# A retention, attention and expert pipeline: from a loop of sixteen slots with a tail to a loop of twenty slots

### Which function is being tuned?

```python
xn = _layernorm(x)
# retention s: 16 heads, keys of 8, values of 16, decaying causal mask, per-head normalisation, silu gate
qk = jnp.einsum('bhsd,bhtd->bhst', qr, kr) * mask
qk = qk / jnp.clip(jnp.abs(qk.sum(-1, keepdims=True)), 1.0, None)
out = normalise(jnp.einsum('bhst,bhtd->bhsd', qk, vr))
s = (silu(g) * out) @ Wo + bo
# block g: attention of 16 heads of 8, then 8 experts (top 2) and a shared one, hidden width 256
h = rmsnorm(xn, norm1_w)
attn = softmax(einsum('bshd,bthd->bhst', h @ wq, h @ wk) * scale)
X = xn + einsum('bhst,bthd->bshd', attn, h @ wv) @ wo
h2 = rmsnorm(X, norm2_w)
combine = top-2 softmax weights of softmax(h2 @ router_w)
g = silu(X + swiglu(h2, shared) + sum_e combine_e * swiglu(h2, expert_e))
x = x + s * g
```

### What does the change do?

The loop has 20 slots, and the part behind it is gone: each of its steps has a slot and a place in it. Retention and row maxima of batch i take slots 0 to 15. Attention scores of the same batch start 8 slots later, in slots 8 to 19, and the last four run in slots 0 to 3 of the next iteration. The 18 expert units of batch i-1 start in slot 9 and end in slot 6 of the next iteration. The front of batch i+1 (transposes, projections, rotary terms, states) is in slots 16 to 19; context, residual, second norm and router of batch i-1 are in slots 5 to 11. The maxima are transposed, sent to DRAM and slotted back after each group of four heads, into `aqp` itself; the copies `aqx` and `akx` and their DMAs go. The slotted queries and keys are loaded by group. Some tiles that shared memory get their own, and X1 is copied into Y (`keep_residual`). The sums of retention and attention share a PSUM bank in five groups per iteration instead of four.

The core of the diff (the programs of ACT and POOL are rearranged in the same manner):

```diff
-NEXT = 6
-U0 = UNITS - H
+K = 20
+LAG = 8
+CS = 9
...
+def moe_plan():
+    uses = []
     for u in range(UNITS):
-        uses += [(f"ga{u}", 6), (f"up{u}", 7 if u < U0 else 6)]
-    uses += [("moe", 7), ("mo", 6)]
+        uses += [(f"ga{u}", 6), (f"up{u}", 6)]
+    return uses + [("moe", 7), ("mo", 6)]
...
-        squares = rot[:, 0, 0:NT * HG * DV].rearrange("p (c m v) -> p c m v", c=NT, m=HG)
-        xn_b = arena[:, 4 * S:5 * S].rearrange("p (i d) -> p i d", i=NT)
+        squares = sb("squares", [P, NT, HG, DV])
+        xn_b = sb("xn_b", [P, NT, D])
         gn = sb("gn", [P, 6, NT * H])
         s_out = sb("s_out", [P, NT, D])
         mx = sb("mx", [P, NT, H])
-        m_hi = sb("m_hi", [P, NT, H], F32R)
-        m2 = sb("m2", [P, NT, 2, H])
+        m_hi = sb("m_hi", [P, G, NT, HG], F32R)
+        m2 = sb("m2", [P, G, NT, 2, HG])
         rows_T = sb("rows_T", [2 * SLOT, S])
-        mTs = rows_T[0:2 * H, :].bitcast(F32R)
...
-            def slot_qk(b):
+            def spill_qk(b, first=False):
 
                 for k, (parts, dst) in enumerate((((aq_hi, aq_hi, aq_lo), d_aq), ((ak_hi, ak_lo, ak_hi), d_ak))):
-                    sp.wait_ge(*bank_read(("aq", "ak")[k], b))
+                    sp.wait_ge(*bank_read(("aq", "ak")[k], b - 1))
+                    if k == 0 and not first:
+                        for g in range(2, G):
+                            sp.wait_ge(*slot_a[g].count(b - 1, slot_a[g].per))
                     for n, part in enumerate(parts):
                         sp.dma_start(dst[:, n, :, :], part[:].bitcast(F32)).then_inc(spilled_a.sem, 16)
-                sp.wait_ge(*x_copied.before(b))
-                sp.wait_ge(*spilled_a.count(b, 96))
+
+            def slot_group(b, g):
+
                 for src, dst in ((d_aq, aqp), (d_ak, akp)):
                     for m in range(HG):
-                        sp.dma_start(dst[SLOT * m:SLOT * m + ROWS, :, :].bitcast(F32),
-                                     src.rearrange("(g m) k d s -> m (k d) g s", m=HG)[m]).then_inc(slot_a.sem, 16)
+                        sp.dma_start(dst[SLOT * m:SLOT * m + ROWS, g, :].bitcast(F32),
+                                     src[g * HG + m].rearrange("k d s -> (k d) s")).then_inc(slot_a[g].sem, 16)
+
+            def slot_maxima(b, g):
+
+                sp.wait_ge(*bank_read(f"mT{g}", b))
+                sp.dma_start(d_m[g], rows_T[0:2 * HG, :]).then_inc(m_spilled.sem, 16)
+                sp.wait_ge(*m_spilled.count(b, 16 * (g + 1)))
+                for m in range(HG):
+                    sp.dma_start(aqp[SLOT * m + ROWS:SLOT * m + MROWS, g, :].bitcast(F32),
+                                 d_m[g].rearrange("(a m) s -> m a s", m=HG)[m]).then_inc(m_slotted[g].sem, 16)
...
+                if A:
+                    if Bs:
+                        sp.wait_ge(*bank_full("sc11_1", b))
+                    slot_group(i, 2)
                 if Bs:
-                    sp.wait_ge(*bank_read("sp", b))
-                    sp.dma_start(s_to, s_out[:].rearrange(flat)).then_inc(s_spilled.sem, 16)
+                    sp.wait_ge(*xn_spilled.count(b, 16))
+                    sp.dma_start(xn_b[:], xn_from).then_inc(xn_b_ld.sem, 16)
                 if C:
                     sp.wait_ge(*Yv.before(c))
                     sp.dma_start(x_res[:], x_again).then_inc(x_res_ld.sem, 16)
+                    sp.wait_ge(*s_spilled.count(c, 16))
+                    sp.dma_start(s_res[:], s_from).then_inc(s_res_ld.sem, 16)
                 if A:
-
                     if Bs:
-                        sp.wait_ge(*bank_full("sc331", b))
-                    sp.wait_ge(*slot_a.count(i, slot_a.per))
-                    sp.dma_start(aqx[:].bitcast(F32), aqp[:].bitcast(F32)).then_inc(x_copied.sem, 16)
-                    sp.dma_start(akx[:].bitcast(F32), akp[:].bitcast(F32)).then_inc(x_copied.sem, 16)
+                        sp.wait_ge(*bank_full("sc15_1", i))
+                    slot_group(i, 3)
+                    slot_maxima(i, 0)
                 if Bs:
-                    sp.wait_ge(*bank_full(f"OU{G - 1}", i))
-                    sp.wait_ge(*xn_spilled.count(b, 16))
-                    sp.dma_start(xn_b, xn_from).then_inc(xn_b_ld.sem, 16)
-                if C:
-                    sp.wait_ge(*bank_full("moe", c))
-                    sp.wait_ge(*s_spilled.count(c, 16))
-                    sp.dma_start(s_res, s_from).then_inc(s_res_ld.sem, 16)
+                    sp.wait_ge(*bank_read("sp", i))
+                    sp.dma_start(s_to, s_out[:].rearrange(flat)).then_inc(s_spilled.sem, 16)
                 if A:
-                    sp.wait_ge(*bank_read("mT", i))
-                    sp.dma_start(d_m, rows_T[0:2 * H, :]).then_inc(m_spilled.sem, 16)
-                    sp.wait_ge(*x_copied.count(i, 32))
-                    sp.wait_ge(*m_spilled.count(i, 16))
-                    for m in range(HG):
-                        sp.dma_start(aqx[SLOT * m + ROWS:SLOT * m + MROWS, :, :].bitcast(F32),
-                                     d_m.rearrange("(a g m) s -> m a g s", a=2, m=HG)[m]).then_inc(m_slotted.sem, 16)
+                    slot_maxima(i, 1)
                 if C:
                     sp.wait_ge(*Yv.count(c, 3))
                     sp.dma_start(out_to, Y[:]).then_inc(stored.sem, 16)
-                if A and not last:
-                    slot_qk(i + 1)
                 if Bs:
-                    sp.wait_ge(*bank_read("wT", b))
+                    sp.wait_ge(*bank_read("wT", i))
                     if C:
                         for k in range(WB):
                             sp.wait_ge(*w_bcast[k].count(c, w_bcast[k].per))
                     sp.dma_start(d_w, wTs).then_inc(w_spilled.sem, 16)
-
-            slot_qk(0)
+                if A:
+                    slot_maxima(i, 2)
+                    slot_maxima(i, 3)
+                if ahead:
+                    spill_qk(i + 1)
+                    sp.wait_ge(*bank_full("sc3_1", i))
+                    sp.wait_ge(*spilled_a.count(i + 1, 96))
+                    slot_group(i + 1, 0)
+                    sp.wait_ge(*bank_full("sc7_1", i))
+                    slot_group(i + 1, 1)
+
+            spill_qk(0, first=True)
+            sp.wait_ge(spilled_a.sem, 96)
+            slot_group(0, 0)
+            slot_group(0, 1)
             iterations(sp, iteration)
...
+            def att_pv(t, b, m, joined):
+
+                g, j = divmod(m, NT)
+                use, ends = {0: ("OU3", t), 1: ("OU4", t), 2: ("OU0", b + 1), 3: ("OU1", t)}[g]
                 if j == 0:
-                    pe.wait_ge(*bank_free(f"OU{g}", b + 1))
-                pe.wait_ge(*bank_read(f"sc{g}{j}1", b))
-                for m in range(HG):
-                    ins_ = mm(bankof(f"OU{g}")[SLOT * m:SLOT * m + OU, :], vt[:, j, g * HG + m, :],
-                              PT[:, (j % 2) * HG + m, :], start=(j == 0), stop=(j == NT - 1), skip_group_check=True)
+                    pe.wait_ge(*bank_free(use, ends))
+                    if g == 0:
...
+                for s in range(K):
+                    early = s < NT
+                    scores = Bs if early else A and s >= LAG
+                    m, of = (s + H - NT, b) if early else (s - LAG, i)
+                    unit, units = unit_at(s), (b if s >= CS else c)
+                    has_unit = (Bs if s >= CS else C) and unit < UNITS
+                    has_down = (Bs if s >= CS else C) and 0 <= unit - 2 < UNITS
+                    if s == 0:
+                        if Bs:
+                            att_pv(i, b, 11, False)
+                    elif s <= NT:
+                        if Bs:
+                            att_pv(i, b, s + H - NT - 1, A)
+                    elif A and s > LAG:
+                        att_pv(i, i, s - LAG - 1, s <= H)
+                    if s % NT == 1 and (Bs if s == 1 else A or (Bs and s == 5)):
+                        sums_transposed(i, s // NT)
+                    if C and s == CS:
+                        pe.wait_ge(*bank_read("moe", c))
+                        four("mo", c, lambda k: moT[:, k * P:(k + 1) * P])
+                    if s == LAG and A and Bs:
+                        pe.wait_ge(*bank_read("h2T", i))
+                    if scores:
+                        att_scores(i, of, m, 0)
+                    if A and s < H:
+                        if s == 0:
+                            pe.wait_ge(*bank_read(f"st{NT - 2}", i - 1))
+                        if s == 7:
+                            pe.wait_ge(*bank_read("av", i))
+                        if Bs and s == 9:
+                            pe.wait_ge(*bank_read("lg", i))
+                        if Bs and s == 12:
+                            pe.wait_ge(*bank_read("wT", i))
+                        max_scores(i, s, 1)
+                    if has_unit:
+                        gate(units, unit)
+                    if Bs and s == 5:
+                        context_transposed(i)
+                    if Bs and s == 6:
```

(241 more changed lines are left out.)

690 lines of the change are left out of this document (311 added, 379 removed).

### Where does the old version spend its time?

How to read it: one execution, slowest core, us unless ns; L and a number is a source line. 1 busy time by engine, 2 the same in 40 slices (tenths; PEclk the granted TensorE clock), 3 DMA queues, 4 the chain that set the end, 5 groups by cost and what they waited for, 6 DMA issues and landing times.

```text
span 2520.4 us, 42140 instructions
## 1 busy us (share of the span) xinstructions
PE 2191.4 (87%) x14064; PEld 1180.5 (47%) x14064; DVE 1632.7 (65%) x2811; ACT 992.5 (39%) x1573; POOL 769.0 (31%) x756
## 2 busy tenths in 40 slices
PE   3879898998979899897979989797998979898976
PEld 2544454454545454454545445454544545454432
DVE  5645576666767676676767667576776757676233
ACT  1024344353434444343434434344443434443531
POOL 0212233241423324142422414242251424233212
PEclk8565799999999999999999989899998999998989
DMA  6020303113040311304030130403013040401110
GB/s 194 1 65 1 116 19 99 47 57 85 22 125 22 100 42 59 84 22 125 22 112 30 61 85 18 125 22 112 30 61 85 18 125 22 121 21 57 36 36 29
DMA packets 94325, 158.21 MB, mean 63 GB/s; under 512 B 9248, under 2 KB 38688, under 8 KB 90016
## 3 DMA queue, kind: packets, MB, share of 16 engines
q1 hardware_dynamic: 75680, 121.79, 16.4%
q10 hardware_dynamic: 18432, 33.56, 4.4%
HBM read 82.71 MB, written 39.06 MB: 48 GB/s over the span
## 4 chain that ended last, share of the span: by engine, by line
PE 58%; issue 22%; DVE 10%; POOL 5%; ACT 2%; DMA 1%; DVEq 1%; POOLq 0%; SPq 0%; ACTq 0%
PE psum L434 56%; POOL hid L1362 2%; POOL gn L1336 1%; DVE mx L882 1%; PE psum L440 1%; PE psum L575 1%; DVE rsc L843 1%; ACT arena L1152 1%; DVE rot L800 1%; POOL rs L1353 1%; POOL rot L1328 1%; DVE hid L977 1%; DVE arena L922 0%; DVEq L790 0%; DVE hid L983 0%
## 5 line engine op out<-in xcount | busy, mean ns | idle before, releaser
L1152 ACT ACTIVATE arena<-psum 128x1024 f32<-128x1024 f32 x512 | 525.2, 1026 | 891.2 <-PE psum L434 891.2
L882 DVE TENSOR_REDUCE mx<-psum 128x2 f32<-128x1024 f32 x512 | 625.4, 1222 | 274.0 <-PE psum L434 273.1
L1362 POOL TENSOR_TENSOR hid<-hid,wbc 128x512 f32<-128x512 f32 x256 | 340.1, 1328 | 1366.3 <-DVE hid L983 1366.3
L434 PE MATMUL psum<-hid,w_down 128*128 128x512 f32 x576 | 315.9, 635 | 1.3 <-POOL hid L1362 1.3
L434 PEld LDWEIGHTS psum<-qd,krm 32*128 32x128 f32 x2048 | 290.9, 202 | 12.8
L434 PE MATMUL psum<-qd,krm 32*128 32x128 f32 x2048 | 295.0, 287 | 0.0
L977 DVE SCALAR_TENSOR_TENSOR hid<-hid,psum 128x512 f32<-128x512 f32 x288 | 197.2, 685 | 149.7 <-ACT hid L1213 149.7
L434 PE MATMUL psum<-aqx,akx 26*128 26x512 f32 x1024 | 264.1, 512 | 31.5 <-issue 11.8
L434 PEld LDWEIGHTS psum<-aqx,akx 26*128 26x128 f32 x1024 | 97.5, 187 | 404.7 <-issue 355.5
L434 PE MATMUL psum<-arena,vt 128*26 128x512 f32 x2048 | 284.7, 629 | 2.1 <-ACT Os L1160 1.8
L434 PE MATMUL psum<-akp,aqp 24*128 24x512 f32 x1024 | 273.3, 529 | 12.1 <-DVE mx L882 10.9
(11 more groups left out here) (177 smaller groups left out, 2715.1 us busy)
## 6 DMA issues: line engine op xcount, KB each, us to landing
wbc<-d_w ACTq DMA_DIRECT2D x128, 256.0 KB, 3.3
aqx<-aqp SPq DMA_DIRECT2D x16, 1024.0 KB, 4.5
akx<-akp SPq DMA_DIRECT2D x16, 1024.0 KB, 8.6
aqp<-d_aq SPq DMA_DIRECT2D x64, 192.0 KB
akp<-d_ak SPq DMA_DIRECT2D x64, 192.0 KB
d_aq<-aq_hi SPq DMA_DIRECT2D x32, 256.0 KB, 3.0
d_ak<-ak_hi SPq DMA_DIRECT2D x32, 256.0 KB, 3.7
x_in<-in_x SPq DMA_DIRECT2D x16, 256.0 KB, 8.8
```

The costliest lines, as they stand in the source:

```text
L434: return pe.matmul(o, l, r, start=start, stop=stop, **kw)
L882: v.tensor_reduce(mx[:, i, h:h + 2], pair(use), AX_X, ALU.max).then_inc(*read(use))
L1152: a.activation(PT[:, k:k + 2, :], pair(use), ACT.Exp).then_inc(*read(use))
L1362: p.tensor_tensor(t, t, wbc[:, e % WB, :], ALU.mult).then_inc(hidw.sem, 1)
```

### How fast was the old version?

| | before |
|---|---|
| median of 3 runs | 2521.57 us (2505.85 to 2526.05) |
| profiled execution | 2522.12 us, span 2520.4 us |
| PE (TensorE matmul) busy | 2191.4 us, 87% |
| DVE (VectorE) busy | 1632.7 us, 65% |
| ACT (ScalarE) busy | 992.5 us, 39% |
| POOL (GpSimd) busy | 769.0 us, 31% |
| chain that ended last, by engine | PE 58%, issue 22%, DVE 10%, POOL 5% |

### What was predicted before the run?

The prediction took TensorE as the bound in most of the 20 slots: 133 us of work plus some 3 us of chains, 136 instead of 145.8 us a period, saving about 140 us over 14 periods, the ends some 30: 2350 us, 2270 to 2440.

### Faster or slower?

The kernel now needs 15.5% more time.

The change made the kernel slower: 2904.29 us median of 4 runs (2891.22 to 2914.08) against 2513.71 us (2505.05 to 2526.05), a ratio of 1.155 (95% interval 1.147 to 1.162). The profiled execution took 2891.2 us.

A forecast was written before the change was run, and what follows sets the result against it.

The forecast's parts named there:

- the strongest way to the other side: Every slot: short in-order chains between five engines raise it from 6.8 to 7.6 us, kernel about 2580 us; slower 0.08.
- 133 us of TensorE's work in a period: One period: slots' 95 us, at most 35.6 us from the rest, an estimated 3 us of added transposes, if nothing stands.
- VectorE is no bound: VectorE: 101.4 us and some 2 us more a period, far from a bound, though it may pace slots 4 to 7.
- the in-order chains: Second norm (slots 7 and 8) and states (slot 19): waiting there should still cost some 3 us a period.
- The standing of the part without slots: Rest of the old period: TensorE stands 15.2 us behind slotted queries, second norm and router; slot work was to run beside it.
- The rival of the prediction: Every slot: chains between five engines raise it from 6.8 to 7.6 us, a period to 152 us; slower 0.08.
- The ends: Iteration 0 perhaps 50 us longer, iteration 1 some 15 us shorter, the tail about 130 instead of 200 us; together some 30 us.

### Why was the prediction wrong?

The prediction took a period of 136 us (146.4 before, over ten periods), in which TensorE is nearly always the bound, and 2350 us in all. Measured were 175.4 us and 2904 us, where the kernel before took 2514. It also named, as the strongest way to the other side, chains between the engines that stretch every slot to 7.6 us and a period to 152 us.

**The work was sized rightly.** It reckoned 133 us of TensorE's work in a period. At full clock it is 130.6 us (127.4 before), the split maxima and one more set of sums included. VectorE is no bound, with 103 of 175 us busy. The DMAs of the grouped maxima and of the single copy of queries and keys do not show on the path either: none of TensorE's waits in ten periods of the profile is put down to them.

**The step that failed is the sentence that the in-order chains cost "some 3 us" a period.** It named the chains through the second norm (slots 7 and 8) and the states (slot 19), and in these slots TensorE waits 12.0 us a period: 4.6 and 1.8 us for the second norm, 5.6 us in slot 19, there for the rotated queries and keys ahead of the states. Places that it did not name add some 10 us: 3.1 in slots 9 and 10, 1.8 in slot 17, 1.6 in slot 13, and 3.8 at the head of the loop. In all TensorE stands for 24.7 us in a period, 9.6 more than before the change. The steps of the former part without slots now stand in queues between slot work, and there other work is ahead of them. The largest case: in one period GpSimd's sum of the rotated queries had its inputs at 1531.8 us and ended at 1540.1, behind a group norm's scaling and an expert weighting, and TensorE stood for 5.6 us a period. With this one operation moved one slot ahead and nothing else changed, the kernel took 2787 us instead of 2904. With three more places changed (the second norm on GpSimd and VectorE, the last steps of the output on VectorE, the broadcasts of the combine weights on ScalarE) it took 2664 us.

**The standing of the part without slots was also misread.** The prediction took its 15.2 us as waits for the slotted queries, the second norm and the router, which work of the slots would cover. In the period it had read, 8.0 of them are the stop at the head of the loop, for which the profile shows no releaser (62.2 us in ten periods), and none is put down to the slotted queries. That stop stayed, at 3.8 us a period.

**The larger part was not in the sum at all: the clock.** Behind the waits in slots 7 to 10, 13 and 19 and at the head of the loop the granted clock fell to 1.2 GHz in each of ten periods, and the matmuls that followed took about twice as long (2.07 us for two that took 1.02 ahead of the wait). At the low level TensorE was busy for 40.3 us of a period (7.7 before), so some 20 us are lost to it, against 4 before. When the waits of slots 7, 8 and 19 were filled with thirteen useless matmuls, what they wait for and all orders unchanged, the kernel took 2783 us instead of 2904: slot 8 fell from 13.0 to 7.9 us as its clock rose from 0.53 to 1.00. The Trainium skill, "TensorE: Matmul & The Clock Gate", section "HAM oscillation — how this bites in real kernels", describes a loop that waits for a DMA in each pass and restarts at the half clock every time. This trace agrees, though the waits are for other engines: the clock is 0.53 in the slot behind the 4.6 us wait.

**So the main cause of the loss**: of the 29.0 us that a period became longer, 16.2 are half clock behind waits of TensorE, 9.6 are more waiting, and 3.2 are more work. With the four places in the in-order queues of GpSimd, VectorE and ScalarE changed, TensorE stood for 15.8 instead of 24.7 us. With these and four useless matmuls a period in what was left of the second norm's waits, the kernel took 2589 us, so that 315 of the 391 us were given back without a change to the arrangement of the slots. No run here made twenty slots faster than the kernel before.

**The rival of the prediction had the sign but not the form.** It had every slot rise from 6.8 to 7.6 us. Slots 0 to 6 took 6.9 us each at a clock of 0.97, four of the twenty (7, 8, 13 and 19) took 58 us of a period, and the other nine took 7.6 on average.

**The ends** were to give some 30 us and gave 7: up to the first row maximum of iteration 2 the kernel took 28 us more, behind that of iteration 15 it took 35 us less.

**What stays open**: the stop of 3 to 4 us a period at the head of the loop (it is missing where an iteration begins without the loop's jump back, which points to the jump, but no run tests that); the wait of 3 us for the row maxima in slots 9 to 11, which the one order tried there did not shorten; 1.8 us in slot 17; and what decides whether the clock falls behind a short wait. The last 72 us between the best run here and the kernel before (2589 against 2517 us on the same chip) were not taken apart by a run; by the split of the period that run has 8.1 us more work at full clock than the kernel before (the four useless matmuls included) and 2.6 us more lost to the low clock, against 2.6 us less of standing.

### What carries over to other kernels?

When a part with idle engines is dissolved into a full loop, follow each of its small chains through the queue of every engine it passes: what counts is not how long an operation takes but what stands ahead of it there, and when its inputs are ready. Price a wait of TensorE with the half clock behind it, not by its own length; here 24.7 us of standing came with 20.1 us lost to the low clock. A useless matmul in a wait that can't be removed is a cheap test of that price.

### What did the hardware show that was not expected?

- A short wait can be enough for the low clock, but its length does not decide it. In slot 13 a wait of 1.4 to 1.8 us was followed by 10.2 us at 1.2 GHz in each of ten periods, and the slot took 11.8 us instead of the 6 us that it took once the wait was gone. A wait of 1.8 us in slot 17 was followed by 3.4 us at 1.2 GHz in four of the same ten periods and by none in the others. When only the sum of the queries was moved, and also when only waits of other slots were filled, the unchanged wait of slot 13 was followed by the low clock in five periods of ten.
- Thirteen additional matmuls a period made the kernel 121 us faster. They are an estimated 12 us of TensorE's time: it was busy for 153.0 us of a period, 10.1 of them lost to the low clock, where the kernel without them has 130.6 us of work at full clock.
- On GpSimd a power of 16 elements a partition takes 2.91 us and one of 4 elements 1.01 us, where a multiplication of 256 elements takes 0.62 us: the small steps are the long ones in that queue.
